# Two gated cross-attention layers with feed-forwards: the score product of attention A goes to the end of its place in the TensorE queue

### Which function is being tuned?

```python
# x, ctx: (16, 128, 1024) f32: 16 tiles of 128 rows x 1024 columns
x = x + tanh(g_xattn[0]) * attention_A(ctx, ctx, layernorm(x))
x = x + tanh(g_ffn[0])   * quantized_gated_ffn(layernorm(x))          # 1024 -> 512 -> 1024, 8-bit values
x = x + tanh(g_xattn[1]) * windowed_attention(layernorm(x), ctx)      # 8 heads, window of 16
x = x + tanh(g_ffn[1])   * big_ffn(layernorm(x))                      # the second half of the kernel

def attention_A(key, value, query):                                   # per tile
    sim = einsum('ncs,nds->ncd', key, query) * 128 ** -0.5            # 128 x 128
    sim = softmax(sim, axis=1)
    return einsum('ncd,nds->ncs', sim, value)
```

### What does the change do?

In place 2, the sim product with its waits goes from ahead of the `qi` transposes to behind the `pvbank` product, the last thing of the place. Nothing else is touched.

```diff
@@ tensor queue, step(), inside "for s in range(NB)"
-                        if A and s == 2:
-                            pe.wait_ge(S["ctxT_in"], 16 * (a + 1))
-                            pe.wait_ge(S["xnT_copied"], a + 1)
-                            if C:
-                                pe.wait_ge(S["q_copied"], c + 1)
-                            elif positive(a):
-                                pe.wait_ge(S["x1_ready"], a)
-                                if DD and positive(d):
-                                    pe.wait_ge(S["q_copied"], d)
-                            for k in range(KD):
-                                ins = pe.matmul(big1[:, 0:P], xnT[:, k, :], ctxT[:, k, :], start=(k == 0),
-                                                stop=(k == KD - 1))
-                            ins.then_inc(S["sim_done"], 1)
                         if DD and s == 2:
                             pe.wait_ge(S["qi_ready"], d + 1)
...
                             transposes(tbank, qi, KI, identb).then_inc(S["qiT_done"], 1)
...
                         t, j, on = block_at(s, 2, c, e, C, E)
                         if on:
...
                             ins.then_inc(S["pv_done"], 1)
 
+                        if A and s == 2:
+                            pe.wait_ge(S["ctxT_in"], 16 * (a + 1))
+                            pe.wait_ge(S["xnT_copied"], a + 1)
+                            if C:
+                                pe.wait_ge(S["q_copied"], c + 1)
+                            elif positive(a):
+                                pe.wait_ge(S["x1_ready"], a)
+                                if DD and positive(d):
+                                    pe.wait_ge(S["q_copied"], d)
+                            for k in range(KD):
+                                ins = pe.matmul(big1[:, 0:P], xnT[:, k, :], ctxT[:, k, :], start=(k == 0),
+                                                stop=(k == KD - 1))
+                            ins.then_inc(S["sim_done"], 1)
```

### What did one profiled run look like?

The page is one execution under the profiler, slowest core; times in us unless marked ns, Lnnn a source line. Parts: engine busy times, 40 slices in busy tenths (PEclk is TensorE's granted clock), DMA queues, the critical chain, the costliest instruction groups (busy, mean ns, idle before and its releaser), DMA issues.

```text
span 1613.7 us, 33086 instructions
## 1 busy us (share of the span) xinstructions
PE 1455.9 (90%) x13380; PEld 917.0 (57%) x13490; DVE 727.7 (45%) x1590; ACT 581.4 (36%) x863; POOL 471.9 (29%) x619
## 2 busy tenths in 40 slices
PE   6568999999999988648999999999999999999995
PEld 3334555555555544326666676676666666766762
DVE  1236778878777876645552131131321411312202
ACT  1366766676676653224521202201112022021110
POOL 1247776667777654302110000000000000000100
PEclk9689999999999999859999999999999999999997
DMA  9322333333333222236621011011010010110101
GB/s 361 113 75 88 109 100 100 111 101 111 113 114 104 75 59 58 66 132 209 203 84 68 12 39 39 0 39 39 0 65 13 29 49 0 39 39 0 53 1 39
DMA packets 94845, 123.11 MB, mean 76 GB/s; under 512 B 13328, under 2 KB 71696, under 8 KB 94736
## 3 DMA queue, kind: packets, MB, share of 16 engines
q1 hardware_dynamic: 86672, 99.76, 19.6%
q10 hardware_dynamic: 8064, 21.85, 3.5%
HBM read 84.86 MB, written 18.87 MB: 64 GB/s over the span
## 4 chain that ended last, share of the span: by engine, by line
PE 47%; DMA 3%; DVE 3%; ACT 2%; issue 1%; POOL 0%; POOLq 0%; DVEq 0%; SPq 0%; ACTq 0%
PE ub L1389 23%; PE yb L1406 22%; PE xbank L1349 1%; DMA inv_up_or_beta<-in_up_w 1%; DMA x_tiles<-in_up_w 1%; DVE down_lo L1232 1%; PE lb L1369 1%; DVE xT L1225 0%; DVE st L1193 0%; DMA inv_up_or_beta<-in_down_w 0%; ACT hT L1168 0%; DVE hT L1265 0%; ACT hf L1164 0%; ACT rl L1160 0%; DMA inv_up_or_beta<-in_ln_beta 0%
## 5 line engine op out<-in xcount | busy, mean ns | idle before, releaser
L1265 DVE TENSOR_TENSOR hT<-hf,hT 128x512 bf16<-128x512 f32 x80 | 59.8, 747 | 539.1 <-ACT hT L1168 539.1
L1389 PE MATMUL ub<-xT,up_hi 128*128 128x256 bf16 x2048 | 254.9, 273 | 0.0
L1406 PE MATMUL yb<-down_hi,hT 128*128 128x512 bf16 x961 | 242.9, 380 | 3.3
L1389 PEld LDWEIGHTS ub<-xT,up_hi 128*128 128x128 bf16 x2048 | 200.4, 98 | 36.8
L1160 ACT ACTIVATE rl<-ub 128x512 f32<-128x512 f32 x64 | 38.1, 595 | 450.6 <-PE ub L1389 450.6
L414 POOL TENSOR_SCALAR kz<-kp,headmask 128x528 f32<-128x528 f32 (+1 forms) x256 | 181.6, 727 | 0.2 <-POOL kz L414 0.2
L1406 PEld LDWEIGHTS yb<-down_hi,hT 128*128 128x128 bf16 x1024 | 99.2, 98 | 104.4 <-issue 1.1
L1389 PE MATMUL ub<-xT,up_lo 128*128 128x256 bf16 x1024 | 132.7, 273 | 0.0
L1406 PE MATMUL yb<-down_lo,hT 128*128 128x512 bf16 x512 | 132.3, 381 | 0.0
L945 PE MATMUL pvbank<-vbd,probsT 128*32 128x68 f32 x4096 | 94.8, 230 | 23.2 <-DMA vbd<-vt 14.8
L1168 ACT ACTIVATE hT<-hf 128x512 bf16<-128x512 f32 x80 | 50.3, 629 | 167.1 <-DVE hf L1257 164.6
(11 more groups left out here) (209 smaller groups left out, 2311.9 us busy)
## 6 DMA issues: line engine op xcount, KB each, us to landing
vbd<-vt SPq DMA_DIRECT2D x512, 34.0 KB, 1.9
x_tiles<-x_scratch SPq DMA_DIRECT2D x32, 512.0 KB, 3.3
x_tiles<-in_x SPq DMA_DIRECT2D x16, 512.0 KB, 3.7
ctxa<-in_ctx SPq DMA_DIRECT2D x16, 512.0 KB, 4.9
ctxT<-in_ctxT SPq DMA_DIRECT2D x16, 512.0 KB, 4.3
ctxc<-in_ctx SPq DMA_DIRECT2D x16, 512.0 KB, 3.5
x_scratch<-x3o ACTq DMA_DIRECT2D x16, 512.0 KB, 3.0
out<-x_tiles ACTq DMA_DIRECT2D x16, 512.0 KB, 2.7
```

The lines of the kernel that those rows point to most:

```text
L1265: dve.tensor_tensor(hT[s][:, 1, :], hf[:], hT[s][:, 0, :], ALU.subtract).then_inc(S["hid_lo"], 1)
L1389: ins = pe.matmul(ub[:, c % 2, W2 * b:W2 * b + W2], w[wa][:, k, c0 + P * b:c0 + P * b + P], xT[xa][:, k, :], start=(q == 0 and k == 0), st ...
L1406: ins = pe.matmul(yb[:, j, HALF * h:HALF * h + HALF], hT[c % 2][:, xa, W2 * b + P * j:W2 * b + P * j + P], w[wa][:, k0 + b, HALF * h:HALF ...
```

### How fast was the old version?

| what | value |
|---|---|
| median of three runs | 1616.48 us (1613.88 to 1617.50) |
| the profiled execution's own time, its span | 1615.84 us, 1613.7 us |
| TensorE, VectorE, ScalarE, GpSimd busy over the span | 90%, 45%, 36%, 29% |
| stretch 340 to 430 us, in the first half: TensorE, VectorE, ScalarE, GpSimd busy | 84.61, 72.26, 62.47, 58.45 of 90 us |
| the same stretch: granted TensorE clock | 1.00 |
| start of the sim product in two steps in a row | 383.63 and 419.05 us |
| its matmuls | 256 instructions, median 275 ns |

### Did it help?

New time over old: 1.0281, so slower.

The kernel after the change takes 1661.08 us (median of 6 runs, 1656.92 to 1661.82), the kernel before 1615.2 us beside it: a ratio of 1.0281, 95% interval 1.0267 to 1.0294, so 45.9 us slower. The profiled execution has a span of 1656.7 us, 43.0 us more than before.

What follows compares the result with a forecast made beforehand. TensorE was taken as busy nearly all the time in full steps, ScalarE's chain deciding what repeats. The first of 13 steps costs 1.02 us, the other 12 cost 0.75 each: 10.0 us, giving 1626.5 us, range 1620.5 to 1631.0.

Steps and rivals of the forecast that it cites:

- `qi` is ready 1.0 us after the copy of the turned x: Place 2: ScalarE finishes qi at 419.97 us, the copy at 418.95, so TensorE stands 1.02 us longer before the transposes.
- ScalarE's chain: From TensorE's query projection (L608) to qi: absorbs 0.27 us of the 1.02 at L513, passes on 0.75 per step.
- the loop of ScalarE, GpSimd and VectorE: Rival: this loop sets the step's period, TensorE falls 1.02 us behind once; about 1617.5 us, no change; chance of same 0.11.
- the cost of the clock: Sim in place 2: the prediction gives no clock term; its only added delay is the 1.02 us wait for qi.
- everything behind place 2 moves by that amount: TensorE's queue behind place 2: no work is removed, so all of it moves by the 1.02 us longer wait.
- The later consumers of sim should not wait: Behind sim: VectorE comes to its maximum after sim would end even now; no added wait.

### Why was the prediction wrong?

The prediction was 1626.5 us, 10 us slower; it came out 45.9 us slower. The side was right, the size was not.

The main cause of the measured outcome is TensorE's clock. The change put two waits in a row ahead of the sim product, 1.90 us for `qi` and 0.89 us, in one step, for the transfer of `vbd`, with 0.40 us of work between (`vbd` holds the values that the pv product, the `pvbank` group, reads); the granted clock fell to 0.50, and the 16 matmuls of sim took 2.9 to 3.8 us in each full step instead of 2.02 us. With seven useless matmuls put into these waits, which end no sooner, sim took 2.05 us again from step 5 on, the step fell from 39.1 to 37.2 us and the kernel from 1661.1 to 1642.7 us. That is half of what a step lost; the longer waits and what they hold up are the other half. The sim product ran slow in all of steps 4 to 15 of the changed kernel, and in none of them in the kernel before, whose wait ahead of sim was at most 1.32 us. The Trainium skill ("TensorE: Matmul & The Clock Gate", section "HAM oscillation — how this bites in real kernels") tells of a kernel in which a short burst of matmuls and a DMA wait of about 3 to 5 us alternate and the clock comes down anew in each round. The trace agrees in the pattern and differs in the size: here waits of 1.90 us and then 0.61 to 1.51 us were enough, and the first of them is for ScalarE and not for a transfer.

A full step grew by 3.6 us, from 35.4 to 39.05 us. In the order in which the runs take it apart:

- 0.57 us for the longer wait for `qi`: the step was 35.98 us where only that was left (sim directly behind the qi transposes, clock at 1.00);
- 0.87 us for putting sim behind the pv product as well: 36.85 us in the changed kernel with the transfers released earlier and the clock held up by useless matmuls. The pv product waited 0.40 us for VectorE to read its forerunner, and sim with it, and VectorE waited for sim in turn (0.32 us). The useless matmuls between the transposes and the pv product did not lengthen this: it starts 1.12 us behind the transposes with them and without them;
- 0.36 us for the wait for the transfer: 37.21 us in the changed kernel with the clock held up alone;
- 1.84 us for the clock: 39.05 us in the changed kernel itself.

They are read from different kernels one after the other, so the edges between them are soft. With the transfers released earlier in both kernels the clock is worth the same, 1.85 us (38.70 to 36.85 us). Thirteen steps of 3.6 us are 47 us; the last sim product did start 46.3 us later (606.97 instead of 560.67 us), and the first half ended 44.3 us later.

Step by step:

- That `qi` is ready 1.0 us after the copy of the turned x, so that the transposes wait where sim did not, was right: the wait became 1.90 us, ended by that very instruction (L559).
- That ScalarE's chain starts from TensorE's query projection, takes up a little of the delay and passes the rest on in each step was right. It was forecast as 0.75 us per step and measured as 0.57 us, in the kernel with sim directly behind the `qi` transposes and the clock at 1.00. There the chain from L608 to the end of `qi` took 11.08 us (412.00 to 423.08) instead of 11.49 us (408.48 to 419.97): it took up 0.41 us and not 0.27 us. A longer wait in this chain, 1.48 us for GpSimd at L519, was no slack: it is still 1.47 us there, as it follows from ScalarE's own L513.
- That the loop of ScalarE, GpSimd and VectorE might set the step by itself, so that only 1.02 us was lost once, was the strongest way to no change. It is excluded by the 35.98 us.
- The step that failed by most, 1.84 us a step: the cost of the clock was put at nothing. Sim takes 2.02 us only as long as the clock stays at 1.00. This time was taken as fixed, while the engine's idle time around the transposes grew from 1.31 us to 2.79 us out of 3.2 us.
- The other step that failed, 1.23 us a step (0.87 and 0.36): "everything behind place 2 moves by that amount", with 1.02 us as the only new wait. The pv product was counted as ready. In the full steps of the kernel before, it mostly did not wait in this place, because 2 us of sim stood ahead of it. When it may start is set by a transfer and by VectorE's read of the pv result before it; in the changed kernel it waited 0.61 to 1.51 us behind the `qi` transposes, ten times of twelve for the transfer and twice for VectorE (0.70 and 0.72 us).
- "The later consumers of sim should not wait" was wrong: VectorE waited 2.08 us for it (L724), and the scales of the other tile (L731) stood behind. With the delay forecast, it would have been right: in the kernel with sim in the middle and the clock up, VectorE shows no wait for sim at L724 in any of the eleven steps from 160 to 570 us.

### What carries over to other kernels?

Before work is moved from behind a wait to ahead of it, read for each moved piece the end of every producer, not only that it did not wait where it stood: a long neighbour ahead of it may have hidden a transfer and a reader. Work that is ready should stand first in an in-order queue, and a product of 2 us that is ready should not wait behind two pieces that are not. And where a change lengthens TensorE's idle time in a step that repeats, price the work behind it at both levels of the clock.

### What did the runs show of the hardware?

- A wait of 1.9 us, the only long one of a step, brought the clock down in seven of twelve steps and left it up in five, in one and the same kernel (sim 2.6 to 3.4 us, or 2.00 us). With five useless matmuls put in it, 0.97 us of work, sim took 2.00 us in all twelve.
- Useless matmuls that fill a wait can pay: 18.4 us here, on the kernel with the two waits.
- Added instructions can cost in a part of the program that they do not touch. 65 added matmuls in the first half went with 9 packets of instructions and 4.8 us more in each round of a loop that comes hundreds of microseconds later (941.3 us from the end of the first half to the end, against 916.7 us in the kernel that lacks only these 65). The kernel with seven useless matmuls per step, which adds 91, did not show it (918.1 us, against 915.3 us in the kernel before). Whoever reads such an experiment by its total alone draws the wrong conclusion; the part that was changed has to be timed by itself.
- Releasing eight transfers of each step earlier gave 12.4 us on the kernel before. By the traces 10.5 us of it fall in the steps where the pipeline drains: the pv products stood idle 5.5 us less, and TensorE's clock was 0.94 there instead of 0.88.
